# GpSimd in place of VectorE for the odd heads' normalisation, from the second batch on

### What does this kernel compute?

```python
sim = jnp.einsum('bhid,bjd->bhij', q, k) + bias      # null column in front
sim = jnp.where(causal_mask, neg, sim)
sim = jnp.where(mask_p[:, None, None, :], sim, neg)
attn = jax.nn.softmax(sim, axis=-1)
out = jnp.einsum('bhij,bjd->bhid', attn, v)
...
y = jax.nn.silu(hf @ w1 + fc1_bias)
return residual + 0.5 * (y @ w2 + fc2_bias)
```

### What does the change do?

From batch 1 on, `normalise_odd` is issued by GpSimd in place of VectorE. The function moves out of VectorE's block, takes the engine as an argument, and has a semaphore increment (`gate`) between its wait and its first instruction. On GpSimd it stands behind `bias_scores`, the powers, the row scaling and the residual base of step p, and before `y_low` of the step's own F1 jobs. Batch 0 keeps it on VectorE.

```diff
+        def normalise_odd(eng, ops, b, p, passed):
+
+            s = (2 * p + 1) % RING
+            eng.wait_ge(rdenom_done, PAIRS * b + p + 1)
+            gate(eng, passed)
+            for qt, (c, w) in enumerate(((1, P), (C0 + 1, N))):
+                i = ops.tensor_scalar(score[:, s, c:c + w], score[:, s, c:c + w],
+                                      rdenom[:, s, qt:qt + 1], None, ALU.mult)
+            i.then_inc(odd_done, 1)
...
-                    for kind, j, c, _ in jobs_b(b, p - 1) + jobs_a(b, p):
+                    for kind, j, c, _ in jobs_b(b, p - 1):
+                        if kind == "F1":
+                            y_low(j, c)
+                    if attends(b) and not (isinstance(b, int) and b == 0):
+                        normalise_odd(pool, g, b, p, pool_passed)
+                    for kind, j, c, _ in jobs_a(b, p):
                         if kind == "F1":
                             y_low(j, c)
...
-            def normalise_odd(b, p):
-
-                s = (2 * p + 1) % RING
-                dve.wait_ge(rdenom_done, PAIRS * b + p + 1)
-                for qt, (c, w) in enumerate(((1, P), (C0 + 1, N))):
-                    i = v.tensor_scalar(score[:, s, c:c + w], score[:, s, c:c + w],
-                                        rdenom[:, s, qt:qt + 1], None, ALU.mult)
-                i.then_inc(odd_done, 1)
...
                         denominators(b, p)
-                        normalise_odd(b, p)
+                        if isinstance(b, int) and b == 0:
+                            normalise_odd(dve, v, b, p, dve_passed)
```

### What does the profiler show before the change?

How to read it: one execution, slowest core, us unless ns; L and a number is a source line. 1 busy time by engine, 2 the same in 40 slices (tenths; PEclk the granted TensorE clock), 3 DMA queues, 4 the chain that set the end, 5 groups by cost and what they waited for, 6 DMA issues and landing times.

```text
span 459.6 us, 10844 instructions
## 1 busy us (share of the span) xinstructions
PE 411.8 (90%) x3244; PEld 363.8 (79%) x3244; DVE 361.9 (79%) x1226; ACT 310.2 (67%) x976; POOL 238.6 (52%) x289
## 2 busy tenths in 40 slices
PE   5676997786999999899989999999989999959996
PEld 5575985575988978798878788888879788849895
DVE  4476589879797898969896989789887978488555
ACT  2386579647788577956886688758795788358313
POOL 4259245446365627744566455563674376443244
PEclk9569599798899999999999999999999999979999
DMA  7642060100000010001000010001000000000000
GB/s 238 236 173 92 5 202 2 49 1 0 2 28 2 13 35 29 0 0 46 26 0 0 11 34 26 0 11 34 26 0 11 11 23 1 13 13 2 24 23 24
DMA packets 12763, 16.85 MB, mean 37 GB/s; under 512 B 2368, under 2 KB 10816, under 8 KB 12608
## 3 DMA queue, kind: packets, MB, share of 16 engines
q1 hardware_dynamic: 11872, 14.59, 9.8%
q10 hardware_dynamic: 864, 1.92, 1.2%
HBM read 14.41 MB, written 2.10 MB: 36 GB/s over the span
## 4 chain that ended last, share of the span: by engine, by line
PE 39%; DVE 25%; issue 17%; ACT 7%; POOL 7%; DMA 2%; DVEq 1%; SPq 0%; ACTq 0%; POOLq 0%
PE G_ps L1097 8%; PE G_ps L1099 7%; PE G_ps L1098 7%; DVE score L924 6%; PE O_ps L1226 5%; PE T_ps L1210 4%; POOL score L475 3%; DVE scratch L824 3%; DVE pT L948 3%; ACT score L634 3%; PE S_ps L1191 2%; PE S_ps L1196 2%; DVE score L939 2%; DMA scratch<-in_wq 2%; DVE o_l L953 2%
## 5 line engine op out<-in xcount | busy, mean ns | idle before, releaser
L634 ACT ACTIVATE score<-score,neg_max 128x129 f32<-128x129 f32 (+1 forms) x256 | 113.6, 447 | 39.6 <-DVE neg_max L924 39.2
L475 POOL TENSOR_TENSOR score<-maskrow,bias 128x386 f32<-128x386 f32 x128 | 118.6, 951 | 11.0 <-PE T_ps L1210 9.6
L924 DVE CUSTOM_DVE_ANT_0 score<-S_ps,score 128x129 f32<-128x129 f32 (+1 forms) x256 | 76.2, 352 | 20.4 <-PE S_ps L1197 20.3
L505 POOL TENSOR_TENSOR y_l<-scratch,y_h 128x512 fp32r<-128x512 f32 x28 | 36.0, 1287 | 87.9 <-ACT y_h L627 87.9
L643 ACT ACTIVATE score<-score,rdenom 128x128 f32<-128x128 f32 (+1 forms) x128 | 51.2, 449 | 35.6 <-DVE rdenom L932 35.6
L1226 PE MATMUL O_ps<-pT,v_live 128*64 128x256 f32 (+1 forms) x512 | 58.4, 350 | 13.0 <-DVE o_l L953 12.5
L1226 PEld LDWEIGHTS O_ps<-pT,v_live 128*64 128x64 f32 x512 | 33.7, 140 | 32.8 <-issue 20.9
L1210 PE MATMUL T_ps<-ident,score 128*128 128x128 f32 x384 | 55.0, 281 | 5.1 <-DVE score L939 4.5
L939 DVE TENSOR_SCALAR score<-score,rdenom 128x128 f32<-128x128 f32 (+1 forms) x128 | 57.2, 488 | 2.3
L1210 PEld LDWEIGHTS T_ps<-ident,score 128*128 128x128 f32 x384 | 45.1, 146 | 6.6 <-issue 6.4
L634 ACT ACTIVATION_READ_ACCUMULATOR score<-score,neg_max 128x1 f32 x256 | 48.3, 189 | 0.0
(11 more groups left out here) (115 smaller groups left out, 1179.7 us busy)
## 6 DMA issues: line engine op xcount, KB each, us to landing
xs<-in_x SPq DMA_DIRECT2D x8, 256.0 KB, 2.7
scratch<-in_q SPq DMA_DIRECT2D x4, 512.0 KB, 3.5
scratch<-in_s SPq DMA_DIRECT2D x4, 512.0 KB, 4.4
scratch<-in_x SPq DMA_DIRECT2D x8, 256.0 KB, 2.7
out_rows<-out_sb SPq DMA_DIRECT2D x16, 128.0 KB, 1.7
bias<-in_bias_rows SPq DMA_DIRECT2D x1, 1544.0 KB, 7.5
scratch<-in_wq SPq DMA_DIRECT2D x2, 512.0 KB, 10.9
scratch<-in_wo SPq DMA_DIRECT2D x2, 512.0 KB, 3.5
```

The lines of the kernel that those rows point to most:

```text
L475: g.tensor_tensor(score[:, h % RING, :], maskrow[:, :], bias[:, h, :], ALU.subtract).then_inc(score_bias, 1)
L634: a.activation(score[:, s, c:c + w], score[:, s, c:c + w], ACT.Exp, bias=neg_max[:, s, qt:qt + 1], scale=-1.0, accum_out=denom[:, s, qt:qt ...
L924: v.tensor_tensor_reduce(out=score[:, s, c:c + w], in0=S_ps[i][:, s0:s0 + w], in1=score[:, s, c:c + w], scale=1.0, scalar=3.0e38, op0=ALU. ...
```

### What were the times without the change?

| | us |
|---|---|
| median of 3 runs | 458.59 |
| lowest, highest | 457.52, 459.97 |
| span of the profiled execution | 459.6 |

### What happened to the run time?

New time over old: 0.970, so faster.

The changed kernel takes 444.81 us (median of 4 runs, 438.87 to 445.22) against 458.05 for the kernel before in the same comparison: a ratio of 0.970, interval 0.963 to 0.976. The profiled execution spans 443.4 us (445.22 us as timed); the one of before spanned 459.6. So 13.2 us were gained by the medians and 16.2 between the two profiled spans, where 23.5 were forecast; 444.8 lies inside the range 429 to 450 and 9 us above the forecast of 435.5. Ratios in this document leave out runs more than 1.5% above the fastest run of the same kernel; medians count every run.

What follows compares the result with a forecast made beforehand. TensorE nearly bounds a steady batch (47.08 of 49.27 us), so at most 2.19 us can go there; batches 1 and 7 are paced by waits. Gains 10.0 + 9 + 4.5 = 23.5 us give 435.5 us, range 429 to 450.

Steps and rivals of the forecast that it cites:

- the pile-up: End of step 4: odd and hidden normalisations on VectorE take 1.98 us each beside four GpSimd score-bias additions.
- steps 4 and 5: Steady batch: the hidden normalisation ends 2.9 us earlier, so the chain of exponentials gains about 1.9 us.
- The GpSimd pair at 0.7 us: Price of one moved pair on GpSimd, taken from the uint8 mask conversion; range 0.5 to 1.5 us.
- The pair itself costs nothing on the path: TensorE's transposes, tightest in step 5: a 0.7 us pair still fits; without cover it would cost 0.8 us a step.
- Steps 7, 0 and 1: Steady batch, where VectorE is the chain: about 0.1 better, 0.2 better and 0.2 worse, together 0.1 us gained.
- Batch 1: Gains in steps 0, 2 and 4 and two half-clock stretches sum to 10.3 us; taken as 9, bounds 4 and 12.
- batch 7: 3.1 us of the hidden-transposes wait and 1.5 of the half-clock stretch go; taken as 4.5 us, bounds 2 and 6.
- Batch 0 at nothing: The added semaphore increment per VectorE pair in batch 0 costs nothing; uncovered, at most 1.4 us.
- the lock: Rival: VectorE and GpSimd block each other in steps 7, 0 and 1, losing 1.9 us per batch; 449 us, chance 0.15.
- What the profile was to show: Signs if right include GpSimd instructions of 0.3 and 0.4 us, steady batch about 47.3 us; if wrong, transposes waiting for GpSimd.
- No change: Rival: TensorE's 47.08 of 49.27 us is the real limit, waits reappearing elsewhere; 457 to 460 us, chance 0.07.
- The slower rival: Transposes wait for the odd head if a pair costs 3.5 us; 489 us, deciding from about 2 us; chance 0.09.

Runs made afterwards that it cites:

- the run with the constant: The changed kernel with GpSimd's factor taken as the constant 1.0 instead of the reciprocal sums read by address; 442.21 us.
- The run with halves: The changed kernel with each odd pair divided from batch 1 on: GpSimd multiplies the 128x128 half, VectorE the 128x256 half, no increment on VectorE; 432.98 us.
- the first two runs: Kernel before, GpSimd waiting for VectorE's pair from batch 1 on: 444.72 us; the second also waits for hidden and x's normalisations: 436.88 us.

### Why was the prediction right, and where its size was wrong?

- **What bounds the kernel, and the pile-up: right.** VectorE's instructions behind GpSimd's additions were the loss of a steady batch. One wait that moves those additions gives 1.8 us there, against 1.9 forecast for steps 4 and 5; the change itself shows 2.01 + 0.16.
- **The GpSimd pair at 0.7 us: the step that failed.** It measured 1.62, outside its own bounds of 0.5 to 1.5. The mask conversion is the same operation at the same sizes from uint8 and was the wrong neighbour. The two additions (1.46 us) were the closer one, and the run with the constant shows that f32 data cost 1.43 without any address.
- **"The pair itself costs nothing on the path": wrong with that price.** Steps 7, 0 and 1 were to give 0.1 us. Steps 6, 7 and 0 take back 0.8: the power of x waits behind the backlog and then runs 1.17 us beside the hidden value, and the transposes of step 7 wait 0.80. A steady batch gained 1.41 to 1.47 us from batch 3 to 5, 7.2 us for batches 2 to 6 instead of 10. The run with halves, where GpSimd's part costs about what was forecast for the whole pair, gains 2.25.
- **Batch 1 and batch 7.** 7.8 us instead of 9, and 3.1 instead of 4.5. By place batch 1 came out near the forecast where it gained: 3.5 us in step 0 (3.3 forecast), 1.6 in step 1 and 1.4 in step 5 (1.5 each, for the stretches at half clock), 1.1 in step 2 (1.4) and 2.0 in step 4 (2.6). The miss is step 3, which takes 1.4 us back: the transposes wait 1.18 us for the pair there. Some 0.85 of it is the pair's, as step 3 takes 4.92 us in the first two runs, which move no pair, and 5.77 here. In batch 7 the steps before the tail gave 4.7 as forecast, and the tail took 1.6 back, where the last transposes wait 1.28 us for a pair that stands behind y's low half and the base rows.
- **Batch 0 at nothing: wrong by 1.0 us,** the increment ahead of VectorE's pair. The other 0.9 us by which the stretch up to batch 1 is longer in the profiled execution is within what batch 0 shows from run to run (below).
- **The sum.** 7.2 + 7.8 + 3.1 - 1.9 = 16.2 us, the difference of the spans; 23.5 had been 10 + 9 + 4.5. Each gain came out below its forecast, though inside its own bounds (0 to 2.19 us a steady batch, 4 to 12, 2 to 6). That the total still lies in the range is partly luck: the range reaches up to 450 for the lock's sake, and that rival did not come as it was told.
- **What the profile was to show.** Of the signs named, the faster hidden normalisation (0.80 us), the short wait for the hidden transposes (0.6 us at most), the clock of 1.00 and the longer hidden value came; the pairs of 0.3 and 0.4 us on GpSimd and the steady batch of 47.3 us did not, and one sign of being wrong did: the transposes wait for GpSimd's score.
- **The rivals.** The lock was to give back 1.9 us of a steady batch. Of the 0.8 that steps 6, 7 and 0 took back, only the 0.42 of step 0 have to do with it, and in another place than named: the hidden value grew (704 to 918 ns), but step 1 stayed at 5.05 us, and what came late in step 0 was GpSimd's power. "No change" is out: the run with halves takes a batch down to 47.01 us. With 2.25 us gained it also passes the ceiling of 2.19 that the prediction took from TensorE's 47.08 busy us; that busy time fell as well, to 46.47. The slower rival's condition, a pair of about 2 us, was missed by 0.4; beyond it the loss is larger than it said. On the lock, the Trainium skill ("Perfetto Trace Analysis", section "Optimizing Scalar/DVE Operations") warns that moving work between the two engines may not help because of the port that they share. The trace agrees in part: 47 us less on VectorE gave nothing in a steady batch that one wait did not give (47.85 against 47.47 us). The run with halves is the other part: there moving work gave 0.5 us a batch beyond the waits (47.01 against 47.52).

### What carries over to other kernels?

Where one engine's instructions last as long as another's beside them, try first to move the other engine's work to a time when nobody waits; one wait a batch at the right place gave here as much as moving 56 pairs (445.27 against 444.81 us). When work is moved, price it by a row with the same data type, and then ask what stands behind it in the queue of the engine that takes it: here the late one was a power of 128x2 that the diff does not touch. If an experiment contradicts another, look in its trace for what it added besides its edit, as with the counter increment: it put each pair off by 0.13 us and cost 1.0 us a batch.

### What was not expected of the hardware?

- GpSimd multiplies 128x256 f32 by one scalar per row in 0.93 us, while adding two 128x256 f32 tensors takes it 0.73: the one-input operation is the slower one. With a constant it takes 0.87.
- A counter increment on VectorE, ahead of an instruction that waits for the one before, delays it from 0.20 to 0.33 us after the reciprocal, in the quiet steps of the runs that have it.
- Batch 0, where the weights are loaded, takes either 49.3 to 51.0 us or 54.1 to 55.8, in kernels that do the same work there. The windows of two kernels, the changed one first:

```profile
25.46:81.08 55.62, 47.43 (x304) 41.06 (x305) 40.01 (x134) 39.57 (x121) 29.81 (x35) 0.77 0.24 84
```

```profile
25.19:74.45 49.26, 40.83 (x303) 35.15 (x303) 40.74 (x134) 39.40 (x121) 30.85 (x35) 0.89 0.27 98
```

The granted clock is 0.77 in the one and 0.89 in the other (the run with halves); the matrix work is the same 303 or 304 matmuls. The difference lies in steps 3 and 4: there the same 112 matmuls keep TensorE busy for 18.85 us at a granted clock of 0.64 in the kernel before, and for 13.97 us at 0.89 in the run with halves. What decides which of them a run gets was not tried. This is why the periods of the later batches, which repeat within 0.1 us from batch 3 to batch 5 of each run shown here at full clock, carry the comparison here rather than single totals.
